# Graph layer of a fused kernel: order of ScalarE's and VectorE's work around sweep 0, and where gate sums and weight units are made

### What does this kernel compute?

```python
x = x + A @ (layernorm(x) @ W0 + b0) / deg(adj)[:, None]   # A = (adj != 0), 4096 x 4096; x is 4096 x 256
x = x + moe(layernorm(x))       # top 2 of 8 experts, 256 -> 1024 -> 256, gelu; gates = layernorm(x) @ Wg + bg
x = x + relu((Dinv (adj + I) Dinv @ layernorm(x)) @ WL.T + bL)   # as a GCN layer, with its own weights
x = x + layernorm(x) with one-hot fields of 16 shifted and added to it, elementwise per row
```

### What was edited?

Seven edits, all ahead of the end of the fourth sweep. ACT takes in sweep 0 one degree sum, then one feature row four rows ahead, where it took four rows for every three sums, ahead of them. The loads of x and the square roots that go with it move by a tile or two. Twelve row tiles' gates are made on PE instead of 16, and 20 on DVE instead of 16, spread anew over sweeps 1 and 2. The low parts of W0 and WL (`split_w0`) are made behind the copies of the transposed rows instead of ahead of them. Of the units of W1, 2, 8 and 6 are taken in sweeps 0, 1 and 2, where it was 2, 7 and 7. In sweep 2 the rows of sweep 1 go through W0 from tile 12 instead of 8.

```diff
-    for s, at in ((0, range(12, 30, 12)), (1, range(4, 30, 4)), (2, range(4, 30, 4))):
+    for s, at in ((0, range(12, 30, 12)), (1, range(8, 30, 3)), (2, range(4, 30, 5))):
...
-    XT_FROM, XT_EACH, XT_TILES, ROWS_OUT_AT, ROWS_OUT_LAST = 22, 2, NT // 2, 8, 20
+    XT_FROM, XT_EACH, XT_TILES = 22, 2, 12
+    ROWS_OUT_AT = {1: 8, 2: 12, 3: 20}
     PIECES = ((0, 4), (4, 4), (8, 8), (16, 8), (24, 8))
-    X_AFTER = {0: 1, 3: 2, 7: 3, 12: 4}
-    ROOT_BEFORE = {0: 0, 4: 1, 8: 2, 13: 3, 21: 4}
+    X_AFTER = {0: 1, 3: 2, 8: 3, 14: 4}
+    ROOT_BEFORE = {0: 0, 4: 1, 7: 2, 15: 3, 22: 4}
...
             take_w0T()
-            split_w0()
             for n in range(XT_TILES):
                 take_transposed(n)
                 if n == 9:
                     split_w0g()
             take_x_gates()
-
-            BESIDE, BEHIND = 2, 5 * E
+            split_w0()
+
             low_sums(0)
             turn_gate_rows(0)
             take_numbers()
             turn_gate_rows(1)
             total_gate_rows()
             done = 0
-            for s in (1, 2):
+            for s, ahead, behind in ((1, 0, 6 * E), (2, 4 * E, 4 * E)):
                 if s == 2:
                     low_sums(1)
-                    x_gates(done, done + 2 * E)
-                    done += 2 * E
+                x_gates(done, done + ahead)
+                done += ahead
                 for k in range(OT):
                     take_rows((s - 1) * OT + k)
-                    x_gates(done, done + BESIDE)
-                    done += BESIDE
-                x_gates(done, done + BEHIND)
-                done += BEHIND
-            assert done == (NT - XT_TILES) * E
+                    x_gates(done, done + 2)
+                    done += 2
+                x_gates(done, done + behind)
+                done += behind
...
             low_sums(2)
+            x_gates(done, (NT - XT_TILES) * E)
             centre_x_gates()
...
             for j in range(NT):
-                next_high_rows(min(NT, 4 + j * 4 // 3), min(NT, 4 + (j + 1) * 4 // 3))
                 add_degree(0, j)
+                if j + 4 < NT:
+                    next_high_rows(j + 4, j + 5)
...
-                at = ROWS_OUT_LAST if s == NS - 1 else ROWS_OUT_AT
+                at = ROWS_OUT_AT[s]
```

### What does the profiler show before the change?

How to read it: one execution, slowest core, us unless ns; L and a number is a source line. 1 busy time by engine, 2 the same in 40 slices (tenths; PEclk the granted TensorE clock), 3 DMA queues, 4 the chain that set the end, 5 groups by cost and what they waited for, 6 DMA issues and landing times. The chain is left out here.

```text
span 1024.8 us, 21683 instructions
## 1 busy us (share of the span) xinstructions
PE 932.8 (91%) x6657; PEld 611.7 (60%) x6658; DVE 579.2 (57%) x1818; ACT 401.2 (39%) x837; POOL 429.6 (42%) x437
## 2 busy tenths in 40 slices
PE   8979999999913899999999999999469999999994
PEld 4344544444512798988989989889334454444542
DVE  6832875937599565565665665665347242251644
ACT  4765759676787533223223223223012101010111
POOL 3452736534476244554554554554454400210110
PEclk9989999999965899999999999999879999999998
DMA  9978999899787422332332322332389979875771
GB/s 333 369 256 287 339 346 334 309 339 377 248 298 206 151 55 48 47 54 44 49 55 42 49 51 46 47 54 45 47 299 402 382 231 324 271 266 167 230 266 41
DMA packets 91577, 199.92 MB, mean 195 GB/s; under 512 B 14241, under 2 KB 47266, under 8 KB 91394
## 3 DMA queue, kind: packets, MB, share of 16 engines
q1 hardware_dynamic: 74482, 168.37, 46.6%
q0 software_dynamic: 17040, 30.87, 14.9%
HBM read 177.05 MB, written 22.16 MB: 194 GB/s over the span
## 5 line engine op out<-in xcount | busy, mean ns | idle before, releaser
L1042 PE MATMUL bank<-adj_f,feat 128*128 128x512 f16 x1024 | 242.2, 391 | 4.6 <-DMA adj_f<-in_adjT 3.1
L1328 ACT ACTIVATE act_f<-bank,b_sb 128x256 f32<-128x256 f32 (+1 forms) x312 | 122.2, 449 | 255.4 <-PE bank L1259 255.4
L1259 PE MATMUL bank<-rT,experts 128*128 128x256 f16 (+1 forms) x1872 | 191.2, 263 | 2.4 <-DVE rT L1367 2.4
L1271 PE MATMUL bank<-experts,act_h 128*128 (+1 forms) x1680 | 189.1, 273 | 0.0
L1729 PE MATMUL bank<-adj_g,feat 128*128 128x512 f16 x768 | 179.7, 388 | 1.2 <-POOL feat L1555 1.2
L1259 PEld LDWEIGHTS bank<-rT,experts 128*128 (+1 forms) x1872 | 168.8, 99 | 19.8 <-DVE rT L1367 2.9
L1042 PEld LDWEIGHTS bank<-adj_f,feat 128*128 128x128 f16 x1024 | 97.1, 96 | 129.9 <-issue 4.9
L1271 PEld LDWEIGHTS bank<-experts,act_h 128*128 128x128 f16 x1680 | 162.9, 98 | 18.3
L925 ACT ACTIVATE spent<-adj_f 128x1024 f16<-128x1024 f32 x128 | 135.1, 1055 | 28.0 <-DMA adj_f<-in_adjT 22.0
L1186 POOL DMA_INDIRECT x_rows<-y,token x70 | 115.3, 1647 | 67.8 <-issue 58.4
L1729 PEld LDWEIGHTS bank<-adj_g,feat 128*128 128x128 f16 x768 | 74.4, 97 | 94.5 <-issue 2.1
(11 more groups left out here) (274 smaller groups left out, 981.2 us busy)
## 6 DMA issues: line engine op xcount, KB each, us to landing
adj_f<-in_adjT SPq DMA_DIRECT2D x128, 512.0 KB, 6.7
adj_g<-in_adjT SPq DMA_DIRECT2D x72, 512.0 KB, 5.9
adj_early<-in_adjT SPq DMA_DIRECT2D x24, 512.0 KB, 6.7
adj_g<-in_adjT SPq DMA_DIRECT2D x48, 256.0 KB, 3.2
unit_f<-in_W SPq DMA_DIRECT2D x16, 512.0 KB, 6.7
stage<-in_W SPq DMA_DIRECT2D x12, 512.0 KB, 6.4
x_ring<-in_x POOLq DMA_DIRECT2D x16, 256.0 KB, 6.9
x_rows<-agg SPq DMA_DIRECT2D x4, 1024.0 KB, 9.2
```

The costliest lines, as they stand in the source:

```text
L1042: last = pe.matmul(mine(s)[ib * DC + c][:, :], feat0[:, j, h, c * P:(c + 1) * P], adj_0[j % RING][:, ib * HALF_SWEEP:(ib + 1) * HALF_SWEEP ...
L1259: last = pe.matmul(pb[2 + q][:, k * SLOT + at:k * SLOT + at + width], w1_part(mine_e * DC + (f // FQ * W2_UNIT0 + c), wh)[:, (f % FQ) * P: ...
L1271: last = pe.matmul(pb[6 + r][:, 0:D], act_h[:, ah, f, r * P:(r + 1) * P], experts[:, ds(e[r] * DC + (W2_UNIT0 + f // UH), 1), wh, (f % UH) ...
L1328: last = a.activation(act_f[q][:, k, at:at + width], pb[2 + q][:, k * SLOT + at:k * SLOT + at + width], ACT.Gelu, bias=b1_sb[:, ds(mine_e ...
```

### How fast was the old version?

| | before |
|---|---|
| median of 3 executions | 1025.94 us (1024.46 to 1026.78) |
| profiled execution, its time / its span | 1026.58 / 1024.8 us |
| busy: PE, DVE, ACT, POOL | 932.8, 579.2, 401.2, 429.6 us |
| `x_gates` product (L646) x128 | 66.7 us on DVE, mean 579 ns with its read-out |
| in 0 to 135 us, POOL's two halves of a unit (L465, L467) | mean 2870 and 2240 ns |
| in 205 to 300 us, DVE idle at L717 for ACT's degree sums | 8.5 us in 2 waits |
| DVE busy in 135 to 160 / 160 to 190 / 190 to 220 us | 18.17 / 18.54 / 17.88 us |

### What was expected?

PE was taken to set the pace from about 30 us in sweep 0 and through sweeps 1 to 3. Gains of 5.1 + 2 + 1.5 = 8.6 us from 1025.94 us gave 1017.3 us, range 1011.5 to 1023.

### What happened to the run time?

Change in run time: -0.39%.

| | before | after |
|---|---|---|
| median of 6 executions | 1026.76 us (1024.46 to 1028.87) | 1022.9 us (1021.04 to 1023.59) |
| ratio after / before | | 0.9961, 95% interval 0.9946 to 0.9977 |
| span of the profiled execution | 1024.8 us | 1021.0 us |
| first read of the sums of sweep 0, 1, 2, 3 by ACT | 86.76, 150.01, 213.27, 276.52 us | 77.64, 145.87, 209.12, 272.37 us |

The kernel is 3.9 us faster. The forecast of 1017.3 us was 8.6 us under the 1025.94 us known at the time, and 9.5 us under the median of six. 1022.9 us lies just inside the range given (1011.5 to 1023), but the gain is less than half of the forecast. The last row of the table tells where the rest is: the change leads by 9.12 us at the end of sweep 0, by 4.14 us at the end of sweep 1, by 4.15 us after each of the next two, and by 3.8 us at the end. Sweep 0 won about what was forecast, and sweep 1 lost 5.0 us of it.

What follows compares the result with a forecast made beforehand.

Steps and rivals of the forecast that it cites:

- Sweeps 1 to 3 are PE without gaps: Sweeps 1 to 3: PE runs without gaps, the rest is a chain behind, so sweep 0's gain of 8.6 us is kept.
- new products: DVE, sweeps 1 and 2: 32 more products cost 21 us against some 40 us idle; sixteen come after sweep 2.
- 5.1 us of work for each 5.2 us: POOL, sweep 1: units every three tiles (5.2 us), 5.1 us each, leave no slack; up to 1 us taken off.
- The rival that was named: Sweep 1: units back up on POOL, adjacency loads wait, PE starves 10 us or more: 1028 us; slower given 0.04.
- The stall of 5.1 us: Sweep 0: PE's wait for the first transposed row's copy goes when W0's and WL's low parts move behind: 5.1 us.
- 2 us of slow clock: Sweep 0, behind PE's wait: half-speed work of 3.5 us gives back about 1.75 us, 2 with the dip's tail.
- Four rows fewer on PE: PE, sweep 0: four rows' transposes and gates less, 0.73 us a tile for two rows, gain 1.5 us.
- ACT's pairing: Sweep 0 before 35 us: even pairing of sum and row, x pieces asked later, may feed PE sooner: 0 to 2 us.

### Why was the prediction right about sweep 0 and wrong about the time?

**The main cause of the measured outcome.** The change wins 9.1 us in sweep 0, 7.1 of them by making the low parts of W0 and WL behind the copies, and gives 5.0 us back in sweep 1, where PE waits 3.2 us for a row bank that DVE has not emptied and then runs the next tile at about half clock. DVE is late because it first needs the second half of the gate weights' rows, and POOL asks for that half only behind unit 2 of W1, which the change moved from tile 4 to tile 8 of sweep 1. This was shown twice: with nothing altered in the changed kernel but that request, put ahead of unit 2, it took 1018.15 us, and with nothing altered but the unit positions, put back, it took 1018.14 us, against 1022.9 us. Sweep 1 then lasted 63.26 us in the first of the two, as in the kernel before (63.25), instead of 68.23.

**The step that failed.** The prediction said that "Sweeps 1 to 3 are PE without gaps" with the rest a chain behind them, "so the gain is kept". It judged DVE by its total idle time in sweeps 1 and 2 (some 40 us for 21 us of new products) and POOL in sweep 1 by 5.1 us of work for each 5.2 us. Neither sum was what mattered. What mattered was one deadline: when DVE takes the first row out of a bank against when PE needs the fifth one. The trace of before had both ends. DVE idled 13.72 us for the second half of the gate rows, and emptied the bank at 112.0 us, 0.8 us before PE needed it near 112.8. A sweep 1 that starts 9.1 us sooner must bring that chain along by 8.3 us at least; its one link that the change moved, unit 2, let it come only 4.15 us sooner at the request, and the first emptied bank 5.1 us (106.9 against 112.0 us). The diff said that unit 2 moved four tiles back, and the program text says that the request stands behind it.

**The rival that was named was not the cause.** The strongest way to a slow outcome was given as units every three tiles that back up on POOL and hold the adjacency loads until PE starves. With those positions kept and only the request moved, PE had no wait listed between 90 and 150 us. A mechanism on POOL in sweep 1 was right; it was the order of its program, not its load.

**The stall of 5.1 us.** The prediction said that making the low parts of W0 and WL behind DVE's copies of the transposed rows would take away PE's wait of 5.1 us and, with it, 2 us of slow clock. That was right: with that edit alone in the kernel before, sweep 0 ended at 79.69 us instead of 86.76, 7.07 us sooner, where 5.1 + 2 = 7.1 us had been summed, and the time was 1019.27 us. So the stall and the clock dip behind it go together, and are worth what was said. The 2 us of clock came out by a wrong reading, though: the prediction let PE work 3.5 us at half clock between 60 and 65 us, where PE stood until 61.95 us. The sweep matmuls of the kernel before in the next window (stretch, PE, PEld, clock, DMA share, GB/s):

```profile
65.00:70.00 5.00, 4.31 (x16) 1.26 (x16) 0.89 0.58 174
```

A mean of 0.89 over 5 us is that of 1.1 us at half clock and the rest at full. As an estimate, PE then worked at half clock from 61.95 to about 66.1 us, and these 4.1 us cost some 2.1 us.

The reading of the stall was also wrong in its parts. The prediction took it as two operations of 2.6 us each. The trace of before has, for DVE and for POOL:

```profile
58.33 0.69 DVE L608 SCALAR_TENSOR_TENSOR w0s<-w_f,w0s 128x512 f16<-128x512 f32 x1 [2.14 <-ACT w0s L976]
58.94 2.62 DVE L608 SCALAR_TENSOR_TENSOR wLs<-w_f,wLs 128x512 f16<-128x512 f32 x1
```
```profile
58.35 2.65 POOL L467 TENSOR_TENSOR experts<-unit_f,experts 128x1024 f16<-128x1024 f32 x1
```

2.14 us are a wait for ACT's high parts, 0.69 us the first operation and 2.62 us the second, equal in shape to the first, which ends 0.6 us after POOL's operation beside it. Made behind the copies, with POOL idle, each of the two took 0.69 us (DVE in the changed kernel):

```profile
73.53 0.69 DVE L609 SCALAR_TENSOR_TENSOR w0s<-w_f,w0s 128x512 f16<-128x512 f32 x1
74.14 0.69 DVE L609 SCALAR_TENSOR_TENSOR wLs<-w_f,wLs 128x512 f16<-128x512 f32 x1
```

The prediction had read the row of the second alone and priced the first by it. The Trainium skill, "SBUF — State Buffer", section "Who interferes with whom", says that a VectorE instruction with two SBUF inputs contends with a GpSimd instruction that reads SBUF, that the pair of ports the two engines share is an exclusive lock, and that the order of issue decides who blocks. By that rule, as an estimate, the second operation gets on when POOL is done at 61.0 us and ends 0.69 us later, near 61.7; the trace agrees, with 61.6.

**Four rows fewer on PE, and ACT's pairing.** The prediction put four rows fewer on PE at 1.5 us (0.73 us a tile of two rows), and ACT's even pairing of degree sum and feature row at 0 to 2 us. The traces part the 9.12 us that sweep 0 won at PE's weight transposes of tile 21, the last point ahead of the first transposed row. They began at 54.86 us in the kernel before (which took 31.90 us more to the end of sweep 0) and at 54.20 us in the changed one (23.44 us more). With the low parts moved alone, in the kernel before, the rest of sweep 0 took 24.75 us. With ACT's order of before put back in the changed kernel, it took 23.44 us again, and in sweep 0 that kernel differs from the one with 24.75 us by the four rows alone. So the low parts are worth 7.15 us, the four rows 1.31 us, and all that comes ahead of tile 21, ACT's pairing included, 0.66 us. The 23.44 us came back in all four kernels that share the code behind that point. The 0.66 us are less sure, as kernels with one order of ACT differ by up to 0.6 us ahead of it.

**More products on DVE.** The claim that 32 more products hide in DVE's idle time held: sweeps 2 and 3 last 63.25 us each, before and after, with 160 products in place of 128. The prediction counted 21 us for the new ones, from 579 ns for a product and some 76 ns for its read-out (the 579 ns are the product alone). DVE's busy time in products and their read-outs rose from 76.4 to 93.3 us, by 16.9. DVE's wait for ACT's sums at the first degrees of sweep 3 fell from 8.5 to 2.3 us.

**What the one step cost.** The forecast was a gain of 8.6 us on 1025.94, and 3.9 were measured. Without the 4.8 us of the late request the same change took 1018.15 us, 0.9 us from the forecast of 1017.3.

### What carries over to other kernels?

When an engine's stage is made to start sooner, list every hand-over of the next stage that has little time to spare, and ask of each whether its supplier moves along by as much; totals of idle time do not answer that. Here a DMA request that POOL issues from its own program could have left at 84.4 us, waited for the unit ahead of it in that program and left at 96.6 us. So when work on that engine is rescheduled, look at what stands behind it and not only at its load. Before one instruction is priced by another of the same line, look at both and at what the neighbour engine does beside them: an operation, a wait for another engine and an operation held up by a neighbour added up to one stall here.

### What did the runs show of the hardware that was not expected?

The same elementwise operation of DVE (128 x 512, float32 and float16 in, float16 out) took 0.69 us with POOL idle and 2.62 us beside a POOL operation on tiles in SBUF. A small one of 128 x 12 elements, 0.16 us in the kernel before (there 128 x 16), took 2.01 us after, while POOL was at a unit (68.31 to 73.3 us). With POOL idle at that point, in the changed kernel with ACT's order of before, it took 0.16 us again. From the changed kernel:

```profile
71.32 2.01 DVE L657 SCALAR_TENSOR_TENSOR norm<-norm,norm 128x12 f32<-128x12 f32 x1
```
```profile
71.17 2.13 POOL L468 TENSOR_TENSOR experts<-unit_f,experts 128x1024 f16<-128x1024 f32 x1
```

A hole of 3.2 us in PE's work cost 5.0 us, since the tile behind it ran in 3.43 us instead of 1.97. The stall of 5.1 us in the kernel before cost 7.07 us in the same manner. In both, the granted clock fell to the lower of its two levels (1.2 of 2.4 GHz) after PE had stood still. Before, it was 0.50 in 60 to 65 us and 0.89 on average in 65 to 70, with PE back at work from 61.95 us; after, it was 0.63 on average in 108 to 112 us and 1.00 in 112 to 116, with PE back from 106.99 us.
